# Experts' scaling behind the Gelus, first-pass units moved forward, and a new end of the last layer

### Which function is being tuned?

```python
# layer 0, experts
h = gelu(einsum('btd,edf->ebtf', x, w1) + b1)
y = einsum('ebtf,efd->ebtd', h, w2) + b2
output = einsum('ebtd,bte->btd', y, comb)      # comb: two experts of eight per token
# layer 1 and 3, attention
attn = softmax(scores); out = einsum('bhqk,bhkd->bhqd', attn, v)
# layer 3, experts
vals, idx = top_k(masked, cap)                 # cap = 160 tokens per expert
xe = x_flat[idx]
h = gelu(einsum('ncd,ndh->nch', xe, W1) + b1)
out = einsum('nch,nhd->ncd', h, W2) + b2
y_flat = x_flat.at[safe_idx.reshape(-1)].set(out.reshape(-1, d), mode='drop')
```

### Which lines change?

Three parts, and a small fourth one. In layer 0, "sc" of an expert stands one item "f" earlier in the list: behind the item that holds its last second product and before the next "da", where it stood behind the next scan step. In layer 1, ten of the second sequence's twenty first-pass items, and its operands' loads, move from the stretch behind the first sequence's end into the first sequence's last groups. In layer 3 the routed experts' items stand closer together and the turns back six items earlier; SyncE writes each 512 slots to DRAM as soon as they are turned, where GpSimd wrote all at once; GpSimd waits for landed gathers once in sixteen and not three times; and the final combination of the first three sequences stands among the last sequence's groups. Last, two input loads are one.

```diff
@@ -408,10 +408,10 @@
                 out.append(("mb1", 0, 0, 0))
-            if s % 2 == 1 and n + 1 < STATES:
-                out.append(("sc", 0, (n // 2) // E0, n // 2))
             if n + 2 < STATES:
                 out.append(("f", 0, (n + 2) // NST, n + 2))
+            if s % 2 == 0 and n + 2 < STATES and (s != 4 or not b):
+                out.append(("sc", 0, (n // 2) // E0, n // 2))
             if s % 2 == 0 and n + 2 < STATES:
@@ -420,6 +420,8 @@
                 out.append(("ac", 0, (n // 2 - 1) // E0, n // 2 - 1))
+            if b and s == 4:
+                out.append(("sc", 0, b, n // 2))
             if b and s == 1:
@@ -471,15 +473,18 @@
             for p in range(4):
-                extras += [(54 + 8 * p, ("eu", l, 0, p)), (58 + 8 * p, ("ed", l, 0, p))]
+                extras += [(53 + 7 * p, ("eu", l, 0, p)), (56 + 7 * p, ("ed", l, 0, p))]
         out += with_extras(main, extras)
...
     for p in range(4, PAIRS):
-        extras += [(2 + 5 * (p - 4), ("eu", l, 0, p)), (4 + 5 * (p - 4), ("ed", l, 0, p))]
-    extras += [(23 + n, ("xb", l, 0, n)) for n in range(ST // 4)]
+        extras += [(1 + 4 * (p - 4), ("eu", l, 0, p)), (3 + 4 * (p - 4), ("ed", l, 0, p))]
+    extras += [(17 + n, ("xb", l, 0, n)) for n in range(ST // 4)]
...
+    last = [len(main) - 1 - main[::-1].index(item) for item in (("bc", l, NB - 1, 2), ("bc", l, NB - 1, 2), ("t", l, NB - 1, 0))]
+    extras += [(at_, ("t", l, b, 2)) for b, at_ in enumerate(last)]
     out += with_extras(main, extras)
-    return out + [("t", l, b, 2) for b in range(NB)]
+    return out + [("t", l, NB - 1, 2)]
@@ -527,13 +532,15 @@
     out = early + [("nm", 0, NB - 1, 0)] + units[:4] + [("tr", 0, NB - 1, 0)] + units[4:] + [("mx", 1, 0, 0)] + chunks(0, 7, 9)
-    main, bc = [], None
-    for g in range(QUADS):
-        group, next_bc = causal_group(0, g)
-        main += later(group, bc) if bc else group
-        bc = next_bc
+    groups = [causal_group(0, g) for g in range(QUADS)]
     head = head_items(1, 1)
-    return out + weave(main, chunks(0, 9, 22), head[:4]) + [("dn", 1, 0, 21), bc] + [("ld", 1, 1, g) for g in range(3)]
+    f = chunks(0, 9, 22)
+    a = [("a", 1, 1, n) for n in range(10)]
+    out += weave(groups[0][0], f[0:6], head[0:2])
+    out += [("ld", 1, 1, 0)] + later(weave(groups[1][0], f[6:12], head[2:4]), groups[0][1])
+    out += [("ld", 1, 1, 1)] + later(weave(groups[2][0], f[12:18], a[0:4]), groups[1][1])
+    out += [("ld", 1, 1, 2)] + later(weave(groups[3][0], f[18:], a[4:10]), groups[2][1])
+    return out + [("dn", 1, 0, 21), groups[3][1]]
@@ -556,9 +563,15 @@
     out = [("ld", 1, b, 3), d[0]]
-    out += placed(weave(a[0:4], chunks(b, 0, 1), sums[0:3]), (0.1, tail1[0]), (0.5, tail1[1])) + [d[1]]
-    out += placed(weave(a[4:8], chunks(b, 1, 3), sums[3:8]), (0.3, tail1[2]), (1, tail1[3]))
-    out += placed(weave(group, a[8:12]), *[(0.2 + 0.19 * n, item) for n, item in enumerate(head2[0:5])])
+    if b == 1:
...
+        out += tail1[0:1] + chunks(b, 0, 1) + tail1[1:2] + a[10:12] + chunks(b, 1, 2) + tail1[2:3] + a[12:13] + chunks(b, 2, 3) + tail1[3:4]
+        out += head2[0:2] + a[13:14] + head2[2:4] + a[14:15] + head2[4:5]
+        a = a[:12] + a[15:]
+    else:
+        out += placed(weave(a[0:4], chunks(b, 0, 1), sums[0:3]), (0.1, tail1[0]), (0.5, tail1[1])) + [d[1]]
+        out += placed(weave(a[4:8], chunks(b, 1, 3), sums[3:8]), (0.3, tail1[2]), (1, tail1[3]))
+        out += placed(weave(group, a[8:12]), *[(0.2 + 0.19 * n, item) for n, item in enumerate(head2[0:5])])
     out += [("ld", 2, c, 0), ("ld", 2, c, 1)] + later(weave(chunks(b, 3, 6), a[12:14]), bc, 1) + [("f", 1, b, 6), ("dn", 1, b, 5)]
@@ -797,7 +810,7 @@
-        s_x = [sem("x_in%d" % b) for b in range(NB)]
+        s_x = [sem("x_in0"), sem("x_in1"), sem("x_in2_3")]
         s_c32, s_c16 = sem("consts_in"), sem("consts16_in")
@@ -1587,7 +1600,7 @@
                 if l == 3:
-                    act.wait_ge(q[l, "gathered"], 16 * TB * (b + 1))
+                    act.wait_ge(q[l, "gathered"], 16 * TB * (b // 2 * 2 + 2))
                 else:
@@ -2269,7 +2282,7 @@
             def first_moments(b):
-                dve.wait_ge(s_x[b], 16)
+                dve.wait_ge(s_x[min(b, 2)], 16)
                 for t in range(TB * b, TB * b + TB):
@@ -2318,11 +2331,9 @@
                 pool.dma_start(xe[:, :, :], slots).then_inc(q[l, "slots_moved"], 16)
-                pool.wait_ge(q[l, "slots_turned"], 2 * (ST // 4))
-                pool.dma_start(slots, xe[:, :, :]).then_inc(q[l, "slots_moved"], 16)
-                pool.wait_ge(q[l, "slots_moved"], 32)
+                pool.wait_ge(q[l, "slots_back"], 16 * (ST // 4))
                 for i in range(NT):
-                    if i and i % TB == 0:
+                    if i == NT // 2:
                         pool.wait_ge(q[l, "gathered"], 16 * i)
@@ -2393,8 +2404,8 @@
             sp.dma_start(c32[:, :], blobs["c32"]).then_inc(s_c32, 16)
-            for b in range(1, NB):
-                sp.dma_start(x[:, TB * b:TB * (b + 1), :], x_in_v[:, TB * b:TB * (b + 1), :]).then_inc(s_x[b], 16)
+            sp.dma_start(x[:, TB:2 * TB, :], x_in_v[:, TB:2 * TB, :]).then_inc(s_x[1], 16)
+            sp.dma_start(x[:, 2 * TB:, :], x_in_v[:, 2 * TB:, :]).then_inc(s_x[2], 16)
             load_columns(0, at["l0"]["w1"][0], wide["l0"], s_experts)
@@ -2515,6 +2526,10 @@
             maxima(3, NB - 1)
+            for n in range(ST // 4):
+                sp.wait_ge(q[3, "slots_turned"], ST // 4 + n + 1)
+                sp.dma_start(slots_d[4 * P * n:4 * P * (n + 1), :].rearrange("(k p) d -> p k d", p=P), xe[:, 4 * n:4 * n + 4, :])\
+                  .then_inc(q[3, "slots_back"], 16)
             for b in range(NB):
```

### What does the profiler show before the change?

How to read it: one execution, slowest core, us unless ns; L and a number is a source line. 1 busy time by engine, 2 the same in 40 slices (tenths; PEclk the granted TensorE clock), 3 DMA queues, 4 the chain that set the end, 5 groups by cost and what they waited for, 6 DMA issues and landing times. The chain is left out here.

```text
span 1847.3 us, 24119 instructions
## 1 busy us (share of the span) xinstructions
PE 1526.6 (83%) x8656; PEld 771.7 (42%) x8656; DVE 1150.5 (62%) x2283; ACT 1075.6 (58%) x1800; POOL 191.9 (10%) x152
## 2 busy tenths in 40 slices
PE   6989989898799688977889868898677778877885
PEld 2556555565355344432444424443233232323342
DVE  4888898999864853456544565434535677765422
ACT  5797787986024147643466434666465535775585
POOL 1522232232000000000000000000000000001003
PEclk9999999999799799977898889987577777896898
DMA  5422232353301110112001121000350333031002
GB/s 181 125 70 80 71 87 74 82 150 91 109 19 53 49 56 18 44 43 82 28 13 33 54 76 35 24 7 10 103 135 3 99 109 89 8 92 30 10 3 75
DMA packets 91623, 116.32 MB, mean 63 GB/s; under 512 B 10096, under 2 KB 71536, under 8 KB 91120
## 3 DMA queue, kind: packets, MB, share of 16 engines
q1 hardware_dynamic: 89808, 110.05, 21.2%
q0 software_dynamic: 1696, 4.72, 0.9%
HBM read 83.27 MB, written 31.46 MB: 62 GB/s over the span
## 5 line engine op out<-in xcount | busy, mean ns | idle before, releaser
L1693 ACT ACTIVATE scratch<-ps 128x1024 f32<-128x1024 f32 x288 | 287.2, 1021 | 189.3 <-PE ps L1310 70.5
L2125 DVE TENSOR_REDUCE neg_max<-ps 128x2 f32<-128x1024 f32 (+2 forms) x224 | 233.2, 1068 | 109.5 <-PE ps L1261 108.5
L1682 ACT ACTIVATE ps<-ps 128x512 f32<-128x512 f32 x256 | 150.1, 586 | 96.0 <-PE ps L1306 95.4
L1340 PE MATMUL ps<-scratch,values 128*32 128x512 f32 (+3 forms) x1344 | 177.2, 615 | 15.6 <-ACT scratch L1693 10.1
L1981 DVE TENSOR_TENSOR_SCAN scratch<-scratch 128x512 f32<-128x512 f32 x128 | 163.7, 1319 | 5.9 <-ACT scratch L1653 5.9
L1889 DVE SCALAR_TENSOR_TENSOR gated<-tanh,ps 128x512 f32<-128x512 f32 x88 | 60.4, 687 | 137.4 <-ACT tanh L1581 137.3
L1581 ACT ACTIVATE tanh<-ps 128x512 f32<-128x512 f32 x88 | 52.3, 595 | 159.7 <-PE ps L1033 159.5
L1068 PE MATMUL ps<-xnt,weights_even 128*128 128x512 f32 x256 | 122.6, 599 | 9.1 <-ACT hidden_shared L1564 8.0
L1033 PE MATMUL ps<-xnt,weights_odd 128*128 128x512 f32 x176 | 111.0, 716 | 0.0
L1036 PE MATMUL ps<-xnt,weights_odd 128*128 128x512 f32 x176 | 100.2, 653 | 11.5 <-DVE values L2107 11.5
L2306 POOL TENSOR_SCALAR variance_eps<-mean_var 128x4 f32<-128x4 f32 x20 | 5.3, 263 | 1000.9 <-DVE mean_var L1809 1000.9
(11 more groups left out here) (329 smaller groups left out, 2869.4 us busy)
## 6 DMA issues: line engine op xcount, KB each, us to landing
scratch<-state_rows SPq DMA_DIRECT2D x64, 512.0 KB, 4.8
scratch<-parts_scratch SPq DMA_DIRECT2D x288, 96.0 KB, 2.3
parts_scratch<-weights_even SPq DMA_DIRECT2D x168, 128.0 KB, 2.4
weights_odd<-in_l SPq DMA_DIRECT2D x8, 519.5 KB, 6.5
weights_even<-in_l SPq DMA_DIRECT2D x1, 4096.0 KB, 15.7
weights_odd<-in_l SPq DMA_DIRECT2D x1, 4096.0 KB, 14.3
parts_scratch<-gated SPq DMA_DIRECT2D x15, 128.0 KB, 2.4
slots_scratch<-head_out SPq DMA_DIRECT2D x5, 256.0 KB, 5.1
```

The costliest lines, as they stand in the source:

```text
L1340: mm = pe.matmul(ps[32 * i:32 * i + 32, PV, q0:q0 + n], (vx[b % 2] if l == 3 else vx[l - 1])[:, c, VW * h:VW * h + 32], grain(l, b, s)[:, ...
L1682: ins = act.activation(bank, bank, ACT.Exp, accum_out=dens[:, j, h:h + 1])
L1693: act.activation(dst, src, ACT.Exp).then_inc(q[l, "exp_done"], 1)
L2125: ins = dve.tensor_reduce(dst, ps[:, base:base + 2, col:col + n], AX.X, ALU.max, negate=True)
```

### What were the times without the change?

| | before |
|---|---|
| median of three runs | 1849.62 us |
| the profiled execution | 1849.13 us |
| its span in the trace | 1847.3 us |
| TensorE busy | 1526.6 us (83%) |
| VectorE busy | 1150.5 us (62%) |
| ScalarE busy | 1075.6 us (58%) |
| GpSimd busy | 191.9 us (10%) |
| mean granted TensorE clock | 0.875 |

### What did the forecast say?

The routed experts' way back was taken to set the end, then the attention's end; VectorE was the fuller engine in layer 0. Gains of 9, 3 and 2 us: 1849.6 - 14 = 1835.6, predicted 1836 us, range 1826 to 1846.

### What happened to the run time?

Run time went down by 1.5%.

The changed kernel took 1823.89 us, the median of four runs (1823.36 to 1827.29), and the kernel before, beside it, 1849.95 us (1845.15 to 1861.74): a ratio of 0.9854 with a 95% interval of 0.9806 to 0.9901, so 18 to 36 us faster, 26 us by the medians. I had forecast 1836 us and a range that began at 1826.

The account below looks back on a forecast made before the run.

Parts of the forecast that it names:

- the three stretches named: The end, layer 1 and layer 0, each touched by the change and each with its own limit.
- 2 us in layer 0: Layer 0: earlier scaling frees the bank TensorE's second product waits 20.8 us for; 2 us taken, VectorE being fuller.
- 3 us in layer 1: Layer 1: ten first-pass units leave a stretch where VectorE is busy 32.71 of 40 us; worth 3 us.
- 9 us at the end: The end: faster way back for routed experts until the attention's end, at about 1832.5, limits; worth 9 us.
- The feared delay: Layer 0: ScalarE, awaiting second products, delays the decay's exponentials about 1 us per expert, 32 times; time near 1873 us.
- 9 us freed behind the first sequence: Layer 1: of the ten moved first-pass units, some stand inside the chain of norms; 9 us estimated freed.
- 6 taken in front of it: Layer 1: TensorE, full where the ten first-pass units go, takes 6 us more.
- the next limit: The end: with the last gather landing at about 1830, the attention's end at about 1832.5 becomes the limit.
- where I had put two: The end: two sequences' gates and residuals, of some 2 us each, follow the attention's end.
- a few us earlier: Layer 3: the change turns the slots a few us earlier.
- 7.6 us from the start of the write to the first gather down to some 3: The end: most of the 7.6 us from write to gather goes; a fifth of the slots remains, some 3 us.
- 4 us of waits between gathers: The end: two of three waits for landed gathers removed, 1.80 us each, 4 us in all.

### Why was the prediction right and wrong?

The direction was right, and so were the three stretches named; the gain of 14 us, to 1836 us, was too small for the measured 1823.9 us (26 us below the 1850.0 us of the kernel before), and the range from 1826 to 1846 just missed it. Three gains were summed, 2 us in layer 0, 3 us in layer 1 and 9 us at the end. The trace of the changed kernel shows about 8.4, 2.7 and 16.2 us, of which 2.1 of the 2.7 us lie where the order is that of before.

**The main cause.** Some 16 of the 26 us come at the end and 8 to 12 in layer 0, and both are waits on engines that work in order, not work saved: busy time on TensorE is 1523.3 us for 1526.6. With only layer 0's scaling moved the kernel took 1839.4 us for 1851.4; with only the places of layer 3's expert items moved, 1840.1; with only layer 3's way back through DRAM changed, 1843.6; with only layer 1's first-pass units moved, 1847.0.

**Layer 0: mechanism seen, term mis-sized.** I read 20.8 us of TensorE waiting for ScalarE's scaling before an expert's second product, and then took 2 us of it, because VectorE was the fuller engine and could be held up by later exponentials. That was a failed step: the 2 us were not worked out from any row. VectorE was full only where it was not waiting: the gate logits, a sequence's summed states and the projection stand behind the late product in TensorE's order, and VectorE waited 15.8 us for them between 40 and 440 us. With the scaling moved alone layer 0 took 466.8 us for 478.7. With ScalarE's order left alone and TensorE doing that product behind the next scan step's matmuls, it took 466.5 us and those waits of VectorE fell to 0.6 us. All of VectorE's listed waits in that window fell from 34.9 us to 18.3 in the one kernel and 19.2 in the other. So it is TensorE's line that cost the time. The feared delay is there on ScalarE, which with the scaling moved waits 24.8 us for TensorE's products in front of it, 25 times about 1 us; but VectorE's waits for the exponentials behind it only rose from 5.9 to 7.6 us (9.4 in the changed kernel). The Trainium skill, "TensorE: Matmul & The Clock Gate", in the section "Part 2: What happens when you issue a matmul", says that matmuls keep program order and only weight loads are pulled ahead. The trace agrees in the place read here: the gate logits' product starts at 209.19, behind the late one at 207.31.

**Layer 1: the trade was right, both terms too small.** I expected 9 us freed behind the first sequence, 6 taken in front of it, 3 in all. With this part alone the stretch in front grew by 9.1 us and the two behind shrank by 3.7 and 7.1, 1.7 us in all; in the changed kernel the same three give 0.6 us. The kernel with this part alone took 4.5 us less (2 to 6 by the interval). The forecast of 3 us lies between, and with both of its terms off by 2 to 3 us, that close a difference is partly luck.

**The end: limit named rightly, and then held fixed.** I said that the routed experts' way back through DRAM sets the end, that its waits would fall, and that the attention's last projection would be the next limit. All of that is so: the last tanh waited 7.17 us for a gather before and waits for none after, and the chain now ends in the attention. But the sum took the attention's end from the profile before, 134.8 us behind the scatter of the fourth sequence's tokens, as if it could not move, and it came at 128.5. That is the failed step that weighs most: 6.3 of the 7.2 us by which the end's gain exceeded my 9. The rest goes with one sequence's gate and residual that follow the projection, where I had put two; the other one stands in front of it. Of the closer places of the experts' items I had said only that they turn the slots "a few us earlier". The experts share ScalarE and TensorE with the attention, and their places changed how the attention itself ran: with only the first four pairs' places changed (each item one to five places earlier in the list), the slots' write and the attention's projection both came 7.1 us earlier and the kernel took 1842.8 us for 1852.3. Most of it lies between the copies of the third sequence's second and third heads' groups (28.6 us for 35.0). There ScalarE's waits for scores fell from 8.6 to 2.2 us, and TensorE's granted clock rose from 0.85 to 1.00, 2.4 GHz; before, 6 us of it stood at 0.53, near the lower level of 1.2 GHz. About 3.5 us goes with the clock, since the old places took 31.5 us in the one execution that kept full speed, and 2.9 us with the waits.

**The way back: near what I said.** I took 7.6 us from the start of the write to the first gather down to some 3, and 4 us of waits between gathers off. From the last turn's end to the first gather it is 3.0 us in the changed kernel. With only the way back changed, the first gather came 4.8 us earlier and the last one's issue 7.9 us, but the end only 6 us, since the slots were still turned late. The five writes of 256 KB landed in 2.3 us (median) where one of 1280 KB took 7.3. The Trainium skill, "DMA: Bandwidth & Descriptors", in the section "Anatomy of one DMA — SWDGE (gpsimd) path", gives for a DMA issued by GpSimd about 2.0 us and a part by size. By it the write of 1280 KB, which GpSimd issued, would take an estimated 5.0 us; the trace does not agree, with 7.3. The small writes go by SyncE's queue, for which that section gives no figure.

**What stays open.** The four parts alone sum to 36 us by their medians (12.0, 4.5, 11.4 and 7.8), and all together gave 26, with an interval of 18 to 36. By stretches the traces add up: at the end 9.6 and 6.0 alone, 16.2 together; in layer 0 11.9 alone and 8.4 together. The middle, from layer 2's first norm to the fourth sequence's scatter, which no part touches, took 777 to 785 us from one execution to the next, and the same order of layer 0 took 3.5 us more in the changed kernel than with the scaling moved alone, so part of that gap is chance; whether some of it is a real overlap between the parts was not tried. Nor is it shown why the granted clock fell in the old order in four executions and not in a fifth, and how much of VectorE's waiting in layer 0 was TensorE's wait and how much the product's own 2 us in the line was not separated.

### What carries over to other kernels?

On an engine that works in order, a wait costs what stands in line behind it. Price it by the waits of the other engines for that engine, not by whether the engine that waits is the fullest one: beside 22.2 us of TensorE's waits before one product stood 15.8 us of VectorE's for products behind it, and some 12 us came back.

Where two streams are woven, moving the items of one moves the other. When a limit is taken over as the next one from the profile before, ask whether the change touches the stream that sets it.

### What was not expected of the hardware?

The granted clock of TensorE differs between executions of one order: in the stretch above, in layer 3's third sequence, it was 0.85 four times (34.9 to 35.0 us) and 1.00 once (31.5 us). Between the scatters of the second and the third sequence's tokens the order is the same in all eight kernels traced here (the one before, the changed one and six with a part of the change or another order in layer 0), and the time went with the clock: 47.7 us at 0.96 in four profiles, 48.2 and 48.3 at 0.93 in two, 49.5 at 0.90 and 53.4 at 0.81. Single profiles differ by such amounts, and only the marks tell where.

A difference can also come back. Earlier in the middle one stretch (1336.7 to 1469.9 us before) took 133.2 and 133.1 us at 0.71 in two profiles and 129.1 to 129.3 us at 0.73 in the other six. Up to the next mark, the first scatter, the two took 95.4 and 95.3 us and the six 98.7, so that 0.6 us was left of the 4. Read a stretch together with the one behind it before a difference is called a gain.
